# Graph layer and 30 feed-forward steps on one core: which engine writes the last first rows, and where the bias additions stand in GpSimd's queue

**Profiler page.** One profiled execution on the slowest core, in us unless ns is written; L12 is line 12 of the kernel. 1 busy time (PEld: TensorE's weight loads), 2 busy tenths in 40 slices (PEclk: granted clock), 3 DMA queues, 4 the chain that ended last, 5 costly groups with the idle time before them and its releaser, 6 DMA issues.

```text
span 1385.6 us, 33323 instructions
## 1 busy us (share of the span) xinstructions
PE 1208.0 (87%) x10912; PEld 868.6 (63%) x10913; DVE 1009.2 (73%) x1934; ACT 773.6 (56%) x1533; POOL 1152.6 (83%) x1350
## 2 busy tenths in 40 slices
PE   0888888788778878589999999999999999999998
PEld 0777777777677768455555555555555555555556
DVE  8443333333333336889999999999999999999986
ACT  4100000000000003879999999999999999999982
POOL 4777777777777773599999999999999999999996
PEclk9655555555555558799999999999999999999999
DMA  8333333333333330000000000000000000000003
GB/s 240 107 107 105 106 107 104 106 107 105 106 107 105 105 107 12 1 1 2 0 0 0 0 0 0 0 0 0 0 0 0 0 0 0 0 0 0 0 1 94
DMA packets 24244, 63.64 MB, mean 46 GB/s; under 512 B 7561, under 2 KB 9268, under 8 KB 24150
## 3 DMA queue, kind: packets, MB, share of 16 engines
q0 software_dynamic: 18816, 51.41, 13.0%
q1 hardware_dynamic: 4894, 10.72, 2.6%
q10 hardware_dynamic: 442, 0.65, 0.2%
HBM read 56.33 MB, written 6.41 MB: 45 GB/s over the span
## 4 chain that ended last, share of the span: by engine, by line
PE 43%; POOL 32%; issue 15%; ACT 4%; DVE 3%; DMA 1%; POOLq 1%; ACTq 0%; DVEq 0%
PE ps L972 26%; POOL gath L383 25%; PE ps L833 7%; PE ps L1013 7%; ACT numT L520 4%; POOL rstep L427 3%; PE ps L988 1%; POOL x_sb L406 1%; DMA x_sb<-in_x_dram 1%; PE ps L888 1%; PE ps L938 1%; POOL vstep L424 1%; POOL vstep L422 1%; DVE x_sb L747 1%; DVE y_sb L740 0%
## 5 line engine op out<-in xcount | busy, mean ns | idle before, releaser
L383 POOL DMA_INDIRECT gath<-ln_scratch,idx x392 | 371.4, 947 | 126.3 <-issue 120.2
L888 PE MATMUL ps<-onehot,gath 128*128 128x64 f32 x1568 | 339.0, 402 | 93.7 <-DVE onehot L680 64.9
L888 PEld LDWEIGHTS ps<-onehot,gath 128*128 128x128 f32 x1568 | 329.5, 313 | 114.1 <-DVE onehot L680 75.7
L432 POOL TENSOR_TENSOR gath<-work,iota_f 128x896 f16<-128x896 f32 x210 | 398.4, 1897 | 0.7 <-DVE iota_f L801 0.7
L972 PE MATMUL ps<-iota_f,w 128*128 128x448 f16 x1624 | 375.5, 354 | 0.0
L508 ACT ACTIVATE gath<-ps,bcol 128x448 f32<-128x448 f32 x406 | 254.8, 628 | 79.9 <-PE ps L972 79.9
L483 ACT COPY lnT<-ps 128x224 f32<-128x224 f32 x28 | 9.7, 346 | 455.0 <-PE ps L833 455.0
L520 ACT ACTIVATE numT<-gath,bcol 128x448 f32<-128x448 f32 x406 | 246.8, 657 | 0.0
L972 PEld LDWEIGHTS ps<-iota_f,w 128*128 128x128 f16 x1624 | 159.4, 98 | 114.7 <-issue 2.0
L790 DVE TENSOR_TENSOR work<-numT,ps 128x896 f32<-128x896 f32 x210 | 225.0, 1072 | 6.0 <-PE ps L833 6.0
L427 POOL TENSOR_TENSOR rstep<-vstep,mhalf 128x4 f32<-128x4 f32 x210 | 212.2, 1011 | 18.8 <-POOL vstep L424 4.6
(11 more groups left out here) (125 smaller groups left out, 1104.5 us busy)
## 6 DMA issues: line engine op xcount, KB each, us to landing
gath<-ln_scratch,idx POOLq DMA_INDIRECT x392, 2.8
ln_scratch<-work SPq DMA_DIRECT2D x7, 448.0 KB, 6.2
x_sb<-in_x_dram SPq DMA_DIRECT2D x7, 384.0 KB, 7.7
out_dram<-x_sb SPq DMA_DIRECT2D x7, 384.0 KB
x_sb<-in_x_dram ACTq DMA_DIRECT2D x7, 60.0 KB, 8.5
out_dram<-x_sb SPq DMA_DIRECT2D x7, 60.0 KB
w_raw<-in_L_gnn_W_self_dram SPq DMA_DIRECT2D x1, 256.0 KB, 11.6
w_raw<-in_L_gnn_W_neigh_dram SPq DMA_DIRECT2D x1, 256.0 KB, 11.9
```

What stands on the lines that cost most here:

```text
L383: nc.gpsimd.indirect_dma_start(out=gath[:, r, :], out_offset=None, in_=ln1_dram[:, :], in_offset=bass.IndirectOffsetOnAxis(ap=idx[:, r:r + ...
L432: nc.gpsimd.tensor_tensor(loT[:, g, :, :], hnT[:, g, :, :], hiT[:, g, :, :], ALU.subtract).then_inc(s_lo, 1)
L888: mm = nc.tensor.matmul(psB[:, j % 2, c * W:(c + 1) * W], rows, onehot[:, j % 2, h, :], start=(h == 0), stop=(h == 1))
```

**Old kernel.**

| what | value |
|---|---|
| median of 3 runs | 1387.37 us (1385.29 to 1387.91) |
| profiled execution | 1387.45 us, span 1385.6 us |
| PE (TensorE) busy | 1208.0 us, 87% |
| POOL (GpSimd) busy | 1152.6 us, 83% |
| DVE (VectorE) busy | 1009.2 us, 73% |
| ACT (ScalarE) busy | 773.6 us, 56% |
| 575 to 612 us: POOL busy, granted TensorE clock | 31.89 of 37.00 us, 0.79 |
| 612 to 1325 us: PE busy, POOL busy, clock | 696.77 and 668.02 of 713.00 us, 1.00 |
| 1330 to 1372 us: PE busy, POOL busy, clock | 37.03 and 40.32 of 42.00 us, 0.96 |

**Reference program.**

```
x = x + gnn(layernorm(x), edges)         # x: 3125 x 256, 50000 edges
h = layernorm(x)
30 times:  h = h + 0.01 * tanh(h)
           h = h * sigmoid(h)            # SiLU
           h = layernorm(h) * w + bias
           h = h @ W.T + b
x = x + h
```

**Modification.** The first rows of groups 5 and 6 are written by VectorE instead of ScalarE, under a semaphore of their own. In GpSimd's slots a bias addition comes last instead of first. Block 2 no longer has its SiLU halves added by GpSimd; TensorE sums both halves for it.

```diff
+        ACT_FIRST = 5
...
         def adds_silu(i):
-            return i % UNROLL in (2, 6, 10)
+            return i > 2 and i % UNROLL in (2, 6, 10)
...
             def bias_residual(g):
-                pool.wait_ge(s_first, g + 1)
+                if g < ACT_FIRST:
+                    pool.wait_ge(s_first, g + 1)
+                else:
+                    pool.wait_ge(s_firstv, g - ACT_FIRST + 1)
...
             def slot(q, i):                          # GpSimd
-                if isinstance(q, int) and q in BIAS_AT:
-                    bias_residual(BIAS_AT.index(q))
                 if lagged(q, 1):
                     add_silu(q, i)
                 if lagged(q, 2):
                     rstd_of(q, 2, (i - 2) % 2)
                 if lagged(q, 4):
                     low_part(q, 4, (i - 4) % NG)
+                if isinstance(q, int) and q in BIAS_AT:
+                    bias_residual(BIAS_AT.index(q))
...
             def layer_step(g):                       # ScalarE
                 if g < NG:
                     squares(g)
-                if g >= LEAD:
+                if LEAD <= g < ACT_FIRST + LEAD:
                     first_rows(g - LEAD)
...
+            def first_rows(g):                       # VectorE
+                dve.wait_ge(s_shift, g + 1)
+                for t in range(g * GT, (g + 1) * GT):
+                    ins = nc.vector.tensor_scalar(y_sb[:, t, :], x_sb[:, t, :], rstd[:, t:t + 1], shift[:, t:t + 1], ALU.mult, ALU.add)
+                ins.then_inc(s_firstv, 1)
...
                 if 1 <= g <= NG:                     # VectorE, layer_step
                     residual(g - 1)
+                if g >= ACT_FIRST + LEAD:
+                    first_rows(g - LEAD)
...
                 if d == 0:                           # TensorE, first_chunk
-                    pe.wait_ge(s_first, q + 1)
+                    if q < ACT_FIRST:
+                        pe.wait_ge(s_first, q + 1)
+                    else:
+                        pe.wait_ge(s_firstv, q - ACT_FIRST + 1)
```

More of the change, by code:

```diff
@@ L209, in gnn_ffn_kernel @@
         s_w16 = sem("split_weights_ready")
+        s_firstv = sem("last_first_rows_ready")
         s_xb = sem("bias_added_to_residual")
```

**Outcome.** Run time stayed within half a per cent, up by 0.14%.

Over 22 runs of each, the kernel before has a median of 1385.26 us (1382.85 to 1387.91) and the changed kernel one of 1387.05 us (1385.61 to 1389.33). The ratio is 1.0014, 95% interval [1.0007, 1.002]: the change costs 1.0 to 2.8 us. The forecast of a gain of 0.7 us has the wrong sign. The profiled execution of the changed kernel took 1386.87 us, span 1385.0 us. It is near its kernel's median, while the one of the kernel before, 1387.45 us, lies 2.2 us over its own: the two profiles laid side by side do not show the loss.

The account below looks back on a forecast made before the run. POOL was taken to set the pace at the hand-over and to be full again at the end. With the hand-over put at 0 and 0.7 us gained at the end: 1387.4 - 0.7 = 1386.7 us, range 1384.4 to 1388.3.

Parts of the forecast that it names:

- POOL sets the pace at the start of the steps: From 580.03 to 607.01 us POOL runs without a gap and TensorE waits for it; removing one pair addition saves 1.14 us.
- the new waiting for VectorE: At the hand-over, eight VectorE row operations of 408 ns delay statistics: about 0.5 us before block 1's rstd, 1.2 before block 2's.
- the slack of the following slots swallows it: After the hand-over, POOL's queue, about 0.5 us later by the sixth block, costs nothing; the stretch is put at 0.
- the end: Last slots: stalls move by a slot, block 205's rstd comes some 2 us sooner, the slow stretch may go; 0.7 us gained.
- The strongest way to be wrong: VectorE's extra 3.3 us are not hidden and the waiting block holds up the two-slot pipeline: then about 1389.5 us.

**Why the prediction was wrong.**

- **Main cause.** In the changed kernel the bias additions stand last in GpSimd's slots, and in the four slots where the feed-forward steps begin this costs the time. With the additions of those four slots alone put first again, and the rest of the change kept, the ratio to the kernel before was 0.999 [0.9981, 0.9999] instead of 1.0014 [1.0007, 1.002]. The profiles show where: in the changed kernel POOL stands idle 1.73 us for block 2's statistics, and its rstd of block 5 ends 32.87 us after block 0's sums are turned, against 31.95 us before; with the four additions first again the gap went and that rstd ended at 31.56 us. The order needs a partner for this gap, the row operations on VectorE: with them block 2's statistics came 12.39 us after block 0's, with the order changed alone 9.03 us, and POOL had no gap. Alone, the order gave 1.0004 [0.9993, 1.0015] and the rows on VectorE 1.0002 [0.9992, 1.0012]; these intervals do not exclude a loss of 0.1%. Whether the gap also needs the third part of the change, the missing pair of block 2, is not shown, since no run had the new order and the rows with that pair left in.
- **Right: POOL sets the pace at the start of the steps.** Without the pair of block 2 alone, rstd of block 5 came 1.09 us sooner, for 1.14 us of work taken away.
- **Mis-sized: the new waiting for VectorE.** The prediction had 0.5 us before rstd of block 1 and 1.2 us before that of block 2, from row operations of 408 ns. Measured were 0.25 us of late start and 1.73 us of idle time. Of the 1.73 us, 1.17 us lie in one row operation: it took 1571 ns where the others took about 404; it started while POOL's bias addition ran and ended just behind it. That operation cannot be priced from a row of the same form measured when POOL was not on a large tile. With the 1.09 us that the missing pair gives back, the sum then is 0.25 + 1.73 - 1.09 = 0.89 us late, and 0.92 was measured.
- **Wrong, the step that failed: "the slack of the following slots swallows it".** The prediction did expect POOL's queue to be about 0.5 us late by the sixth block, and put the whole stretch at 0. No such slack shows in the slots that follow. Block 8's sums came 7.58 us behind rstd of block 5 in six of the eleven profiles, whether that rstd had ended at 30.86 or at 32.88 us, and later in the other five. From block 8 to block 203 the loop took 724.64 to 725.00 us in all eleven, whether block 8 had been reached at 38.44 or 43.52 us. Both POOL (668 of 713 us) and TensorE (697 of 713) are nearly full there, and what is late at its start is late at its end. What did hide part of the 0.92 us was TensorE in the kernel before: in three of its four profiles it came out of a stretch at 1.2 GHz too late for rstd of block 5 and lost 0.6 to 0.7 us there itself.
- **Mechanism right in part, size too large: the end.** The prediction kept 0.7 us of gain because a stretch at 1.2 GHz before the last rows might go. Moving the last three bias additions behind the slot's other work did shift the stalls by a slot. The slow stretch moved with them in two of three profiles of the change, into the last products behind a new wait of about 2.1 us for rstd, where four matmuls took 1.06 instead of 0.60 us. From block 203 to the last result the changed kernel took 43.58, 43.34 and 43.59 us, the kernel before 43.87, 43.83, 43.61 and 43.59: 0.2 us in the mean.
- **The strongest way to be wrong was named, and is half of it:** VectorE's extra work not hidden, 1389.5 us. It was not hidden where the bias additions came last; with the four of them first again the same work on VectorE cost nothing that shows.
- **Luck.** The forecast of 1386.7 us lies 0.35 us from the measured 1387.05, but only because its base, 1387.4 us from three runs, was 2.1 us over the median of 22 and the gain had the wrong sign.
- **What stays open.** The size of the loss, 1.0 to 2.8 us, is not laid out in full. POOL's rstd of block 5 is 0.9 to 1.1 us late in every profile of the changed kernel. From block 0's sums to the last result, however, its three profiles took 808.67, 811.70 and 808.90 us and the four of the kernel before 808.02 to 809.08 us, and these four executions lie 1.0 to 2.2 us over the medians of their kernels. The excess in the one of 811.70 us is seen: TensorE, after waiting 1.81 us for the pair and 1.21 us for rstd behind the last of the four bias additions, ran the next block at 1.2 GHz (1.70 us for four matmuls instead of 0.92), and POOL stood idle 2.44 us for its sums; block 8 was then reached at 43.52 instead of 40.45 us. The same happened with the bias additions last alone (42.26 us), and in none of the seven profiles in which those four additions came first. How often it happens over all timed runs was not measured.

**What to carry to other kernels.**

Before work is moved to the end of a queue, look at what stands behind it: here a long operation that waited for nobody had filled the time in which another engine was late, and once it was done too early the engine stood idle for 1.73 us. Work moved between engines is priced where it will run, beside what the other engines do at that moment: a row operation of 0.4 us became one of 1.57 us. And before a lateness at the entrance of a loop is priced at nothing, name the wait that would take it up: in this loop, with two engines nearly full, none did.

**What the runs showed of the hardware that was not expected.**

- VectorE and POOL held each other up on operations from SBUF to SBUF. A row operation of 112x256 on VectorE took 1571, 1581 and 1578 ns when it started in the midst of POOL's bias addition of 112x1024, and 1078 ns when it started in the pair; without such a POOL operation beside it it took 397 to 412 ns. The other way round, POOL's rstd of four values took 1.24 us where VectorE's first four rows ran beside it, and 1.01 us elsewhere. The Trainium skill's page "SBUF — State Buffer", section "SBUF: two separate sides", says that the port pair which VectorE and GpSimd share is an exclusive lock, that a VectorE operation in a two-port mode, or one with two inputs from SBUF, and a GpSimd operation take it for a whole instruction, and that the loser blocks. The trace agrees with the blocking: the row operation ended at 584.19 us, 0.15 us behind the bias addition's 584.04. In which mode it ran, no run here shows.
- VectorE's sums of two inputs of 128x896, which read PSUM beside SBUF, showed no such thing in these traces: 1.05 to 1.09 us in the changed kernel, with POOL busy or idle.
- The granted clock of TensorE fell to 1.2 GHz (0.50) behind stalls of 1.1 to 2.1 us in some traces of a kernel and not in others: of four traces of the kernel before, with waits of 1.1 to 1.7 us in the last slots in all of them, two had such a stretch there.
